# Three-bank gather units, a third penalty buffer and earlier words in a two-layer graph kernel

### What is the reference?

```python
mask = adj != 0                                    # adj: (8192, 8192) int32
vals = jnp.max(jnp.where(mask[:, :, None], X[None], neg), axis=1)
x = layernorm(x + vals)                            # layer 0
h = x @ W
e = leaky_relu((h @ a_src)[:, None] + (h @ a_dst)[None, :], 0.2)
valid = (adj > 0) & (h.sum(axis=1) != 0)[None, :]
att = softmax(where(valid, e, -1e9), axis=1)
attention = where(att >= 1e-4, att, 0) * valid.sum(axis=1)[:, None]
x = layernorm(x + elu(h + attention @ h))          # layer 1
```

### Which lines change?

Layer 0's gathers no longer go in two pairs and a single bank per step, but in units of three banks that run across steps (107 units of three, then 2, 1 and 1 in each chunk); two units of three PSUM banks alternate. For that, the transposed tile and the rank share one PSUM bank, and the next transposes wait for the rank's eviction. Extra gathers have a maximum of their own, merged at the end of a chunk, and a second extra selection is made before the maximum of the first. ScalarE's penalty pass is split from the conversion and put between the code eviction and the first selections of the next step; the packing of the word moves from the fourth step of a group to the third, and TensorE loads it in the fifth step of the group before. The queue that issues the field transfer (after the second penalty tile's store) is as it was. In layer 1 the penalty buffers are three instead of two; scratch tiles share memory with others to make room.

```diff
+    unit_sizes = [TRIPLE] * ((NBLK * PICKS - 4) // TRIPLE) + [2, 1, 1]
+    place_of = [(i, e) for i in range(UNITS) for e in range(unit_sizes[i])]
...
-        pen = sb1("pen", [P, 2, PW], BF16)
+        pen = sb1("pen", [P, 3, PW], BF16)
...
-        ps_g, ps_x, ps_c = ps[:, 0:BLOCKS, :], ps[:, 5, :], ps[:, 6, :]
-        ps_t = ps[:, 7, :].bitcast(BF16)
+        ps_g, ps_x = [ps[:, 0:TRIPLE, :], ps[:, TRIPLE:2 * TRIPLE, :]], ps[:, 6, :]
+        ps_c, ps_t = ps[:, 7, :], ps[:, 7, :].bitcast(BF16)[:, 0:CHUNK]
...
+        pen_of = [0, 1, 2, 1]
+        counts_in = [1, 4, 3, 6]
+        COUNT_CREDIT = 4
...
             def load_pen(t, k):
-                n = PIECES * t + k
-                sp.wait_ge(counted, n + 1)
+                sp.wait_ge(counted, PIECES * t + counts_in[k])
...
                         take_code(b + 2 * BLOCKS, ga, k)
+                        if k > 0:
+                            penalize(m + 3, gb, k - 1)
+                        take_first(b + 2 * BLOCKS, ga, k)
                         if k == 1:
                             sum_excess(m + 1)
                             make_fields(m + 1)
-                        if k == 3:
+                        if k == 2:
                             pack_fields(m + 1, three_apart[(g + 1) % GROUPS])
...
-                if not isinstance(u, int) or u > 1:
-                    pe.wait_ge(t_out, u if j == 0 else u - 1)
+                if not isinstance(u, int) or u > 0:
+                    pe.wait_ge(code_ready, u)
...
-                        for p in range(2):
-                            pe.wait_ge(pair_kept[p], b + 1)
-                            for q in (2 * p, 2 * p + 1):
-                                last = gather(ps_g[:, q, :], g * BLOCKS + q, picked[:, q, :])
-                            last.then_inc(pair_done[p], 1)
-                        if j > 0:
-                            gather_more(*late)
-                        ranks(b + 2 * BLOCKS, ga, k)
-                        pe.wait_ge(solo_kept, b + 1)
-                        gather(ps_g[:, 4, :], g * BLOCKS + 4, picked[:, 4, :]).then_inc(solo_done, 1)
+                        for q in range(BLOCKS):
+                            i, e = place_of[j * BLOCKS + q]
+                            if e == 0:
+                                pe.wait_ge(unit_kept[i % 2], c * (UNITS // 2) + i // 2 + 1)
+                            last = gather(ps_g[i % 2][:, e, :], g * BLOCKS + q, picked[:, q, :])
+                            if e == unit_sizes[i] - 1:
+                                last.then_inc(unit_done[i % 2], 1)
+                            if q == 1 and k == PICKS - 1:
+                                pe.wait_ge(picks_ready, m + 3)
+                                pe.reg_mov(held, read_picks(pe, three_apart[(g + 1) % GROUPS]))
+                            if q == 2:
+                                ranks(b + 2 * BLOCKS, ga, k)
+                            if q == 3 and j > 0:
+                                gather_more(*late)
...
+            def keep_unit(i, c):
+                par, size, nth = i % 2, unit_sizes[i], i // 2
+                acc, got = best[:, par, 0:size, :], ps_g[par][:, 0:size, :]
+                dve.wait_ge(unit_done[par], c * (UNITS // 2) + nth + 1)
...
+                    dve.tensor_tensor(acc, acc, got, ALU.max).then_inc(unit_kept[par], 1)
...
             def keep_extras(more, slot, q):
                 with dve.If(more > 0):
...
                         with dve.Fori(1, rounds) as e:
+                            dve.wait_ge(x_gathered, base + e - 1)
+                            carry(dve)
+                            dve.tensor_scalar(sel_y[:, :], code[:, slot, q, :],
...
+                            keep_extra(base + e - 1)
+                    keep_extra(base + rounds - 1)
```

More of the change, by code:

```diff
@@ L30 @@
 FLOOR = -1.0e38
+LEAST = -3.4028234663852886e38
 NO_LOGIT = -1.0e20
@@ L53, in resnorm_graph_kernel @@
     RANKS = PICKS - 1
+    TRIPLE = 3
+    unit_sizes = [TRIPLE] * ((NBLK * PICKS - 4) // TRIPLE) + [2, 1, 1]
+    UNITS = len(unit_sizes)
+    assert sum(unit_sizes) == NBLK * PICKS and UNITS % 2 == 0
+    place_of = [(i, e) for i in range(UNITS) for e in range(unit_sizes[i])]
+    ends_in = [[i for n, (i, e) in enumerate(place_of) if n // BLOCKS == j and e == unit_sizes[i] - 1]
+               for j in range(NBLK)]
     d_dram = nc.dram_tensor("d_scratch", (1, N), F32, kind="Internal").ap()
@@ L87, in resnorm_graph_kernel @@
         sel_x = sb0("sel_x", [P, BLOCKS, CHUNK], BF16)
-        best = sb0("best", [P, BLOCKS, CHUNK], F32)
+        sel_y = sb0("sel_y", [P, CHUNK], BF16)
+        best = sb0("best", [P, 2, TRIPLE, CHUNK], F32)
+        best_x = sb0("best_x", [P, CHUNK], F32)
         pen_o = sb0("pen_o", [P, TILES, GCOLS], BF16)
@@ L101, in resnorm_graph_kernel @@
         picks = sb0("picks", [1, 4, 1], I32)
-        low_g = sb0("low_g", [P, GROUPS, F], F32)
+        low_g = best.rearrange("p s e n -> p (s e n)")[:, 0:GROUPS * F].rearrange("p (g f) -> p g f", f=F)
         low_p = sb0("low_p", [P, F], F32)
@@ L136, in resnorm_graph_kernel @@
         t_y = sb1("t_y", [P, F], F32)
-        t_e = sb1("t_e", [P, F], F32)
+        t_e = W_sb[:, :]
         t_p = sb1("t_p", [P, F], F32)
-        t_q = sb1("t_q", [P, F], F32)
+        t_q = x_all[:, NBLK - 1, :]
         mean = sb1("mean", [P, 2], F32)
         var_all = sb1("var_all", [P, NT], F32)
-        std_all = sb1("std_all", [P, NT], F32)
-        rstd_all = sb1("rstd_all", [P, NT], F32)
+        std_all = s_all
+        rstd_all = var_all
         l1.close()
         ps = ctx.enter_context(nc.psum_tensor("ps", [P, 8, 512], F32))
-        ps_g, ps_x, ps_c = ps[:, 0:BLOCKS, :], ps[:, 5, :], ps[:, 6, :]
-        ps_t = ps[:, 7, :].bitcast(BF16)
+        ps_g, ps_x = [ps[:, 0:TRIPLE, :], ps[:, TRIPLE:2 * TRIPLE, :]], ps[:, 6, :]
+        ps_c, ps_t = ps[:, 7, :], ps[:, 7, :].bitcast(BF16)[:, 0:CHUNK]
         ps_max, ps_x1T = [ps[:, 0, :], ps[:, 1, :]], [ps[:, 2, :], ps[:, 3, :]]
@@ L183, in resnorm_graph_kernel @@
         sel_ready = sem("sel_ready")
[L184 to L187, removed]
+        unit_done = [sem("unit_done0"), sem("unit_done1")]
+        unit_kept = [sem("unit_kept0"), sem("unit_kept1")]
         maxima_step = sem("maxima_step")
@@ L213, in resnorm_graph_kernel @@
         d_in = sem("d_in")
-        pen_in = [sem("pen_in0"), sem("pen_in1")]
+        pen_in = [sem("pen_in0"), sem("pen_in1"), sem("pen_in2")]
         low_ready = sem("low_ready")
@@ L266, in _ @@
         def _(sp):
-            for s, credit in ((groups_done, 1), (picks_ready, 1), (pair_kept[0], 1), (pair_kept[1], 1),
-                              (solo_kept, 1), (maxima_kept, 1), (x_maxed, 1)):
+            for s, credit in ((groups_done, 1), (picks_ready, 1), (unit_kept[0], 1), (unit_kept[1], 1),
+                              (maxima_kept, 1), (x_maxed, 1)):
                 sp.sem_inc(s, credit)
-            for s, credit in ((turned, 2 * RUNS), (turned_out, 2), (mixed, 2), (counted, 2), (fin_step, 1)):
+            for s, credit in ((turned, 2 * RUNS), (turned_out, 2), (mixed, 2), (counted, COUNT_CREDIT), (fin_step, 1)):
                 sp.sem_inc(s, credit)
@@ L349, in load_pen @@
             def load_pen(t, k):
-                n = PIECES * t + k
-                sp.wait_ge(counted, n + 1)
+                sp.wait_ge(counted, PIECES * t + counts_in[k])
                 carry(sp)
-                sp.dma_start(pen[:, k % 2, :], pen_dram[bass.ds(t * P, P), k * PW:(k + 1) * PW]
-                             ).then_inc(pen_in[k % 2], 16)
+                sp.dma_start(pen[:, pen_of[k], :], pen_dram[bass.ds(t * P, P), k * PW:(k + 1) * PW]
+                             ).then_inc(pen_in[pen_of[k]], 16)
             with sp.Fori(0, NT) as t:
@@ L422, in convert, with penalize @@
                                ACT.Sign).then_inc(converted, 1)
+            def penalize(m, g, t):
                 if not isinstance(m, int) or m > 0:
@@ L431, in take_transposed, with take_first @@
                     act.wait_ge(rank_done, u if j == 0 else u - 1)
-                act.activation(adj_t[:, j % 2, :], ps_t[:, (j % 2) * CHUNK:(j % 2 + 1) * CHUNK], ACT.Square
-                               ).then_inc(t_out, 1)
+                act.activation(adj_t[:, j % 2, :], ps_t, ACT.Square).then_inc(t_out, 1)
             def take_code(u, g, q):
                 act.wait_ge(rank_done, u + 1)
-                act.activation(code[:, three_apart[g], q, :], ps_c[:, :], ACT.Copy).then_inc(code_ready, 1)
-                act.activation(first[:, three_apart[g], q, :], ps_c[:, :], ACT.Relu, bias=edge[:, 0:1]
-                               ).then_inc(first_ready, 1)
+                act.activation(code[:, three_apart[g], q, :], ps_c, ACT.Copy).then_inc(code_ready, 1)
+            def take_first(u, g, q):
+                act.wait_ge(code_ready, u + 1)
+                act.activation(first[:, three_apart[g], q, :], code[:, three_apart[g], q, :], ACT.Relu,
```

(86 more changed lines are left out.)

3 lines of the change are left out of this document (1 added, 2 removed).

### What did one profiled run look like?

The page is one execution under the profiler, slowest core; times in us unless marked ns, Lnnn a source line. Parts: engine busy times, 40 slices in busy tenths (PEclk is TensorE's granted clock), DMA queues, the critical chain, the costliest instruction groups (busy, mean ns, idle before and its releaser), DMA issues.

```text
span 6886.2 us, 124404 instructions
## 1 busy us (share of the span) xinstructions
PE 5784.8 (84%) x34108; PEld 3478.1 (51%) x34583; DVE 6091.8 (88%) x7121; ACT 4918.2 (71%) x7980; POOL 5.8 (0%) x34
## 2 busy tenths in 40 slices
PE   4999989988989999998999989886477777777777
PEld 2444434444444444444444444443477777777776
DVE  7998988888889988998989889884799999999997
ACT  6776757666767766776767667662588888888886
POOL 0000000000000000000000000000000000000000
PEclk9999999999999999999999999997788888898888
DMA  3333323333333333333333333330222222222222
GB/s 102 101 93 91 94 79 90 90 91 87 93 87 93 96 87 92 100 94 90 95 93 94 92 84 96 90 89 24 82 72 65 69 70 65 72 66 68 70 66 65
DMA packets 311457, 574.55 MB, mean 83 GB/s; under 512 B 35346, under 2 KB 169190, under 8 KB 310518
## 3 DMA queue, kind: packets, MB, share of 16 engines
q1 hardware_dynamic: 301988, 561.01, 29.3%
q10 hardware_dynamic: 8658, 4.23, 0.3%
HBM read 422.60 MB, written 141.43 MB: 82 GB/s over the span
## 4 chain that ended last, share of the span: by engine, by line
PE 60%; DVE 20%; issue 11%; ACT 5%; DVEq 3%; DMA 0%; ACTq 0%; SPq 0%; another core or an unknown queue 0%
PE ps L664 39%; PE ps L804 9%; DVE best L893 8%; PE ps L796 6%; DVE best L910 3%; PE ps L647 3%; PE ps L656 3%; DVE wts L1116 2%; DVE wts L1057 2%; ACT wts L556 2%; ACT wT L576 2%; DVEq L919 1%; ACT pen L562 1%; DVE best L901 1%; DVE sel_all L882 0%
## 5 line engine op out<-in xcount | busy, mean ns | idle before, releaser
L664 PE MATMUL ps<-sel_all,parts 128*128 128x512 bf16 x15136 | 3707.4, 383 | 220.4 <-DVE best L893 180.9
L893 DVE TENSOR_TENSOR best<-best,ps 128x1024 f32<-128x1024 f32 x2048 | 2483.9, 1218 | 175.6 <-PE ps L664 130.4
L664 PEld LDWEIGHTS ps<-sel_all,parts 128*128 128x128 bf16 x15600 | 1466.4, 99 | 1889.2 <-DVE best L893 341.6
L437 ACT ACTIVATE code<-ps 128x512 bf16<-128x512 f32 x1050 | 624.1, 594 | 1242.8 <-PE ps L656 1114.1
L804 PE MATMUL ps<-hid,wT 128*128 128x128 f32 x8192 | 1045.6, 285 | 43.4 <-ACT wT L576 43.4
L804 PEld LDWEIGHTS ps<-hid,wT 128*128 128x128 f32 x8192 | 1007.7, 201 | 55.2 <-ACT wT L576 55.2
L796 PE MATMUL ps<-identf,wts 128*128 128x128 f32 x4096 | 583.6, 293 | 464.6 <-DVE wts L1116 464.6
L882 DVE TENSOR_SCALAR sel_all<-code,cap_k 128x2560 bf16<-128x2560 bf16 x833 | 735.3, 883 | 142.4 <-DVE best L910 100.4
L796 PEld LDWEIGHTS ps<-identf,wts 128*128 128x128 f32 x4096 | 502.3, 151 | 491.1 <-DVE wts L1116 367.6
L438 ACT ACTIVATE sel_all<-ps,edge 128x512 bf16<-128x512 f32 x1050 | 714.2, 680 | 0.0
L432 ACT ACTIVATE adj_t<-ps 128x512 bf16<-128x512 bf16 x1050 | 615.0, 586 | 120.8 <-PE ps L647 120.0
(11 more groups left out here) (134 smaller groups left out, 2814.2 us busy)
## 6 DMA issues: line engine op xcount, KB each, us to landing
adj_i<-in_adj SPq DMA_DIRECT2D x848, 317.5 KB, 3.4
pen_scratch<-pen_o SPq DMA_DIRECT2D x844, 158.8 KB, 3.4
pen<-pen_scratch SPq DMA_DIRECT2D x256, 512.0 KB, 3.8
m_x<-in_x SPq DMA_DIRECT2D x16, 256.0 KB, 2.8
dcol<-d_scratch SPq DMA_DIRECT2D x1, 4096.0 KB, 11.9
out_x<-x_all SPq DMA_DIRECT2D x4, 1024.0 KB, 7.5
x_all<-in_x ACTq DMA_DIRECT2D x13, 280.0 KB, 4.2
counts<-code SPq DMA_DIRECT2D x209, 5.0 KB
```

The lines of the kernel that those rows point to most:

```text
L437: act.activation(code[:, three_apart[g], q, :], ps_c[:, :], ACT.Copy).then_inc(code_ready, 1)
L664: last = pe.matmul(dst, parts[:, part, blk, :], picked, start=(part == 0), stop=(part == 2))
L893: dve.tensor_tensor(acc, acc, got, ALU.max).then_inc(pair_kept[p], 1)
```

### What were the times without the change?

| what | us |
|---|---|
| median of 3 runs | 6895.63 |
| lowest, highest | 6888.33, 6898.37 |
| the profiled execution's own time | 6887.9 |
| its span | 6886.2 |
| TensorE matmuls busy, share | 5784.8, 84% |
| VectorE busy, share | 6091.8, 88% |
| ScalarE busy, share | 4918.2, 71% |
| chain that ended last: TensorE, VectorE, issue, ScalarE | 60%, 20%, 11%, 5% |

### What was predicted before the run?

TensorE and VectorE were taken as nearly full in layer 0, VectorE as full in layer 1; 6,896 - 208 - 65 - 65 + 520 + 20 gave about 7,098 us, taken as 7,050 us, range 6,660 to 7,230 us.

### What happened to the run time?

Slower: a run takes 11.9% more time than it did.

| what | before, us | after, us |
|---|---|---|
| median of 4 runs | 6891.98 | 7705.47 |
| lowest, highest | 6882.97, 6898.37 | 7695.94, 7718.01 |
| ratio, 95% interval | | 1.1186, 1.1172 to 1.12 |
| span of the profiled execution | 6886.2 | 7708.3 |
| layer 0: start of its last merge of maxima | 4653.9 | 5480.8 |

The time was forecast at 7,050 us with a range to 7,230 us; the measured one lies above it. All of the loss is in layer 0: 5480.8 - 4653.9 = 826.9 us. Layer 1 is 5 us shorter.

What follows compares the result with a forecast made beforehand.

Steps and rivals of the forecast that it cites:

- 338 us of gains: Both layers: 208 us from longer maxima, 65 us from second selections, 65 us from layer 1's third penalty buffer.
- The standing itself: Layer 0: ScalarE's stall of 2.5 us for the late fields reaches TensorE once in each of 208 groups, +520 us.
- the forecast's chain: Layer 0, from a group's third rank through penalty, transfers, field issue, flight and packing to the next transposed tile: 6.5 us.
- The flight: Layer 0: the field transfer's time after its 0.72 us issue and before the packing, estimated at 2 us.
- The deduction of 48 us for waits that the stall would cover: Layer 0: part of the stall covers waits already there, so 7,050 us was taken instead of about 7,098 us.
- 208 us from fewer, longer maxima: Layer 0, VectorE: five banks of a step cost 2.92 us instead of 3.12 us, 0.2 us a step.
- 65 us from earlier second selections: Layer 0, TensorE: its 112.5 us of waiting behind second selects may halve, about 65 us in the whole layer.
- 65 us from the third penalty buffer in layer 1: Layer 1, where VectorE is full: the third buffer takes away its 73.4 us of waiting for penalties, 65 us.
- the shared bank's 20 us: Layer 0: a group's first eviction, waiting for VectorE, holds the next transposes, +0.1 us a group, 20 us in the sum.
- The strongest way to the other side: Layer 0: fields land early enough, or VectorE's backlog covers ScalarE's stall; gains stand nearly alone at 6,620 us.

### Why the prediction had the side right and the time wrong

**The main cause.** The change made ScalarE read, in the third step of each group, five numbers whose transfer is issued only behind the second tile's penalty of that same step. ScalarE stood for that transfer 776 us in all, 3.71 us in each group; TensorE stood 663 us at the rank, the matmul that needs ScalarE's next transposed tile, and ran its matmuls after it at half clock. With the transfer issued one tile earlier, and nothing else changed, the kernel took 6811.6 us instead of 7705.5 us: 894 us. With the order alone put into the old kernel, that took 7288.5 us instead of 6888.5 us.

**What failed.** The forecast of 7,050 us took 338 us of gains off the old time and put 492 us on for the late transfer and the shared bank, after a deduction for waits that the stall would cover. Measured were 77 us of gains and 894 us of loss. So some 400 of the missing 655 us lie in the price of the wait, 292 us of it in the slower matmuls behind each pause, which the sum left out, and some 260 us in gains that did not come.

**The mechanism was right.** The forecast named this path step by step: penalty after the third rank, two transfers, the field issue, flight, packing, and only then the transposed tile. All of it is on the trace, in that order.

**Its size was off: 520 us forecast, 894 us measured.** Two terms fell short, the second by far the more.
- The standing itself was taken as 2.5 us a group, 520 us. TensorE's wait at the rank was 3.14 us a group, 653 us in layer 0, of which 628 us went away when the transfer was issued one tile earlier. From the start of the third rank to the start of the next the forecast's chain was 6.5 us; on the timeline it is 7.28 us on average over the groups. The flight, an estimate of 2 us behind an issue of 0.72 us, has the smaller part in that: from the start of the issue to the read it was 3.07 us on average, behind two large transfers in the same queue. With the same transfer issued ahead of those two it was 1.80 us. The Trainium skill, DMA: Bandwidth & Descriptors, "Queues, rings and completion order", says that descriptors are consumed in ring order on each DMA engine, and that the semaphore increment lands only after every earlier write of that engine; these two numbers agree.
- The slow clock was not in the sum at all. In the group shown, after a pause of 3.9 us TensorE's granted clock was 0.50 for some 5 us, the 1.2 GHz level, and six gathers took 2.77 us instead of 1.46 us. Over layer 0 the matmuls were busy 4442.75 us at a mean granted clock of 0.93; with the transfer issued one tile earlier they were busy 4150.83 us at 0.99: 292 us. The Trainium skill, TensorE: Matmul & The Clock Gate, "Part 1: The HAM clock gate", names 1.2 GHz as the idle state and 2.4 GHz as the busy one; the windows with 0.50 and 1.00 agree. With pauses of about 1 us (the transfer issued before the large ones) the clock stayed at 1.00 in the group shown and at a mean of 0.99 over layer 0, and 2.35 us less of ScalarE's waiting a group was worth 724 us.

**The deduction of 48 us for waits that the stall would cover was of the right sign.** TensorE's other idle time in layer 0 was 28 us less than with the transfer issued one tile earlier. Against the old kernel it fell by 144 us, but most of that belongs to the rest of the change.

**The gains were oversized: 338 us forecast, 77 us measured** (6811.6 us against 6888.5 us, all of the change but the late transfer). Three terms made them up.
- 208 us from fewer, longer maxima. With the transfer issued one tile earlier the rows of the maxima did fall by 210 us, from 2483.9 + 699.5 us to 2932.5 + 21.9 + 19.4 us, and one of three banks took 1,750 ns, as forecast. But VectorE's busy time in layer 0 fell by 68 us only, from 4045.46 to 3977.50 us, with its idle time as before (505 and 501 us), and layer 0 ended 71 us earlier. Instructions that follow one another closely overlap: before, up to the end of layer 0, the rows of VectorE summed to 4345.0 us for 4050.1 us busy, 295 us of overlap; afterwards to 4164.1 us for 3982.1 us, 182 us. So 113 us of the fixed cost that fewer instructions save had been hidden already, and copies and merges at the ends of chunks took some 35 us more. On the timeline a maximum over two banks that ended at 2000.15 us had its successor start at 2000.07 us, so some 80 of the 148 ns of fixed time overlap and some 68 ns remain. The Trainium skill, Vector Engine (DVE) Microarchitecture Reference, "5.2 Measured stream behaviour on trn2", states about 75 ns per instruction after queue overlap; the trace agrees nearly, and priced with that figure the maxima would have saved by estimate half of the 208 us.
- 65 us from earlier second selections. TensorE had waited 129.7 us for them. That wait is gone, but before the same gathers it now waits 83.1 us for the maximum of the extra gather before: 47 us less, of the expected order.
- 65 us from the third penalty buffer in layer 1. The buffer did what it was to do: VectorE's wait of 73.4 us for penalties is gone. But from its first to its last subtraction layer 1 took 1945.7 us instead of 1950.8 us, 5 us less, since nearly the same wait came back at another line.

The maxima of layer 0 in the old kernel, and in the new one with the transfer issued one tile earlier:

```profile
L893 DVE TENSOR_TENSOR best<-best,ps 128x1024 f32<-128x1024 f32 x2048 | 2483.9, 1218 | 175.6 <-PE ps L664 130.4 <-DVE best L910 22.7 <-issue 13.2
L901 DVE TENSOR_TENSOR best<-best,ps 128x512 f32<-128x512 f32 x1024 | 699.5, 683 | 0.0
```

```profile
L919 DVE TENSOR_TENSOR best<-best,ps 128x1536 f32<-128x1536 f32 x1680 | 2932.5, 1750 | 350.1 <-PE ps L681 318.7 <-remote 12.4
```

VectorE's rows in layer 1 after the change (5,700 to 7,600 us):

```profile
L1091 DVE CUSTOM_DVE_ANT_0 wts<-wts,pen 128x2048 f32<-128x2048 f32 x249 | 570.1, 2290 | 9.9 <-DVE wts L1076 1.1 <-DVE wts L1081 0.2
...
L1081 DVE SCALAR_TENSOR_TENSOR wts<-dcol,wts 128x2048 f32<-128x2048 f32 x62 | 142.1, 2292 | 60.2 <-ACT wts L578 60.1
```

VectorE now reaches the fourth piece before ScalarE has made its first half, and waits 60.1 us there. ScalarE in turn waits for TensorE's mixing of the previous tile: 231.8 us, where it was 195.1 us. So VectorE was busy nearly all the time and yet not alone in setting the pace. Which of the three engines of this ring must get faster was not tried.

**Of the shared bank's 20 us little was seen where the forecast put them.** With the transfer issued one tile earlier TensorE's matmuls waited 1.7 us for the code eviction before the transposes of layer 0, the place that the forecast named. But they waited 25 us at the rank for the transposed tile, where the old kernel had 0.1 us; whether the shared bank or the rank's new place in the step brings that was not tried.

**The strongest way to the other side** was that the fields arrive early enough, at 6,620 us. With the transfer issued one tile earlier that is what happened, and the kernel came out 1.15% faster than before, not 4%.

### What carries over to other kernels?

When a consumer is moved earlier, the whole chain that feeds it must be moved too: here one engine read a value in the step in which a queue still had to issue it, behind a tile that had itself been moved later. On an in-order queue a small urgent transfer goes ahead of the large ones, and its price is read from issue to arrival with what stands ahead of it. Before a saving on an engine is counted in full, ask how much of the fixed cost overlaps already, and which wait ends next when the named one goes.

### What did the runs show of the hardware?

The same transfer of five numbers took 1.74 us (median of 209 groups) from the start of its issue to the reader's start when it was issued ahead of two large transfers, and 2.97 us when issued about 1 us behind the first of them. Maxima of VectorE that follow one another closely overlapped by some 80 ns on the timeline, and before the change the rows of its instructions in layer 0 summed to 295 us more than it was busy. In the group shown, a pause of 3.9 us on TensorE was followed by 4 us at a granted clock of 0.50 and 2 us at 0.69; a pause of about 1 us left it at 1.00. Where TensorE loads a register from memory in the step in which the value is packed, its next gather started 0.92 to 1.50 us after the packing, 0.99 us in the median of 38 groups.
